# Chunked attention: cross scores as two matmuls a head, and the causal mask added by VectorE in PSUM

### Which function is being tuned?

```python
g = sigmoid(x @ Wg.T + bg)
q = rms_norm(x @ Wq.T) * qk_gain          # by head, DK = 128
k = rms_norm(x @ Wk.T)
v = x @ Wv.T
# n chunks of C = 64
scores = einsum('bhntd,bhnsd->bhnts', q, k) / sqrt(DK)
attn = softmax(where(tril(C, C), scores, -inf))
y_in = einsum('bhnts,bhnsd->bhntd', attn, v)
kv = einsum('bhntd,bhnte->bhnde', k, v)
gamma = exp(sum(log(g), over the chunk))
# over the chunks: yc = q_n @ state;  state = state * gamma_n + kv_n
y = (y_in + y_cross).reshape(...) @ Wo.T
```

### Which lines change?

The scores of a chunk are no longer preceded by a matmul that writes the mask into the bank; the first head's matmul opens the bank, and VectorE adds the mask, in place in PSUM, before it looks for the maximum. The mask stays in float32 and is broadcast over the heads. The cross scores of one head are two matmuls of 192 and 64 columns, both with 128 rows of keys, where there were three (128 columns with 128 keys, twice 64 columns with 64 keys). Half of the rows that the new matmuls write in the outer blocks are read by nobody, and the views that read the bank move by one block.

```diff
-        between, mask = k.sb("between", [P, 3, P]), k.sb("mask", [P, H, CHUNK], BF16)
+        between, mask = k.sb("between", [P, 3, P]), k.sb("mask", [P, CHUNK])
...
-                    for h in range(H):
-                        nc.vector.tensor_copy(mask[:, h, :], rm[:, :])
...
                 bank = small[D_BANK[tb]]
-                nc.tensor.matmul(bank[:, :], c.ident_b[:, :], mask[:, :, :], start=True, stop=True, skip_group_check=True)
                 for h in range(H):
                     for half in range(2):
                         t = slice(tb * P + half * CHUNK, tb * P + (half + 1) * CHUNK)
                         last = nc.tensor.matmul(bank[half * CHUNK:(half + 1) * CHUNK, h * CHUNK:(h + 1) * CHUNK], qt[:, h, t],
-                                                kt[:, h, t], start=False, stop=True, skip_group_check=True)
+                                                kt[:, h, t], start=h == 0, stop=True, skip_group_check=True)
...
                 for hh in range(2):
                     h, at = 2 * p + hh, hh * SEQ
-                    nc.tensor.matmul(bank[:, at:at + P], kt[:, h, 0:P], qt[:, h, P:SEQ], start=hh == 0, stop=True,
+                    nc.tensor.matmul(bank[:, at:at + 192], kt[:, h, 0:P], qt[:, h, CHUNK:SEQ], start=hh == 0, stop=True,
                                      skip_group_check=True)
-                    nc.tensor.matmul(bank[0:CHUNK, at + P:at + 192], kt[:, h, 0:CHUNK], qt[:, h, CHUNK:P], start=False, stop=True,
-                                     skip_group_check=True)
-                    last = nc.tensor.matmul(bank[0:CHUNK, at + 192:at + SEQ], kt[:, h, P:192], qt[:, h, 192:SEQ], start=False,
+                    last = nc.tensor.matmul(bank[:, at + 192:at + SEQ], kt[:, h, P:SEQ], qt[:, h, 192:SEQ], start=False,
                                             stop=True, skip_group_check=True)
...
-                                     small[X_BANK[p]][0:CHUNK, :].rearrange("p (h b t) -> p h b t", h=2, t=CHUNK)[:, :, 2:4, :],
+                                     small[X_BANK[p]][0:CHUNK, :].rearrange("p (h b t) -> p h b t", h=2, t=CHUNK)[:, :, 0:4:3, :],
...
                 scores = small[D_BANK[tb]][:, :].rearrange("p (h s) -> p h s", s=CHUNK)
+                nc.vector.tensor_tensor(scores, scores, mask[:, :].unsqueeze(1).to_broadcast([P, H, CHUNK]),
+                                        ALU.add).then_inc(masked, 1)
+                hold(dve, masked, u + 1)
                 nc.vector.tensor_reduce(top[tb][:, :], scores, AX.X, ALU.max).then_inc(top_ready, 1)
...
-                far = small[X_BANK[p]][:, :].rearrange("p (h b t) -> p h b t", h=2, t=CHUNK)[:, :, 0:2, :]
+                far = small[X_BANK[p]][:, :].rearrange("p (h b t) -> p h b t", h=2, t=CHUNK)[:, :, 1:3, :]
```

More of the change, by code:

```diff
@@ L996, in chunked_attention @@
             rq, rk, rv = (ks.sb(f"raw{n}", [P, WIDTH]) for n in "qkv")
-            rm, wo, wvt = ks.sb("rawm", [P, CHUNK]), ks.sb("wo", [P, H, P]), ks.sb("wvt", [P, H, P])
+            wo, wvt = ks.sb("wo", [P, H, P]), ks.sb("wvt", [P, H, P])
             b_turn, b_m = ks.bank("b_turn", 2), ks.bank("b_m", 2)
@@ L1006, in _ @@
                     for dst, name in ((rq[:, :], "wq"), (rk[:, :], "wk"), (wg[:, :], "wg"), (bg[:, :], "bg"), (gain[:, :], "gain"),
-                                      (between[:, :, :], "between"), (rm[:, :], "mask")):
+                                      (between[:, :, :], "between"), (mask[:, :], "mask")):
                         sp.dma_start(dst, w[name]).then_inc(loaded, 16)
@@ L1055, in chunked_attention @@
         PT_BANK, D_BANK, X_BANK = (0, 1), (2, 0), (1, 2, 0, 1)
+        masked = k.sem("masked")
         (presets, xs_high, xs_ready, qk_done, raw_ready, sq_ready, ss_ready, root_ready, inverted, rms_ready, nd_ready,
```

### What did one profiled run look like?

One profiled execution on the slowest core, in us unless ns is written; L12 is line 12 of the kernel. 1 busy time (PEld: TensorE's weight loads), 2 busy tenths in 40 slices (PEclk: granted clock), 3 DMA queues, 4 the chain that ended last, 5 costly groups with the idle time before them and its releaser, 6 DMA issues. The chain is left out here.

```text
span 4654.5 us, 85716 instructions
## 1 busy us (share of the span) xinstructions
PE 4143.9 (89%) x30558; PEld 3087.4 (66%) x30558; DVE 2463.8 (53%) x4069; ACT 2458.3 (53%) x5381; POOL 1242.6 (27%) x1311
## 2 busy tenths in 40 slices
PE   4999876999999999786999986999979999999977
PEld 3666544777777776453777763777758888888844
DVE  4666563444444444434555644444435666666655
ACT  2555545666666666553455544444444555555544
POOL 2322201333333333101333320000004444444400
PEclk9999988999999999897999997999988999999989
DMA  3444300000000000002677750000000000000000
GB/s 110 129 123 124 85 2 28 1 1 1 2 1 1 2 1 2 10 0 57 168 181 179 180 132 25 1 0 0 1 21 1 2 1 1 2 1 2 1 5 36
DMA packets 200317, 188.70 MB, mean 41 GB/s; under 512 B 37529, under 2 KB 196840, under 8 KB 199162
## 3 DMA queue, kind: packets, MB, share of 16 engines
q1 hardware_dynamic: 196864, 182.53, 15.2%
q10 hardware_dynamic: 3072, 1.05, 0.1%
HBM read 104.71 MB, written 63.96 MB: 36 GB/s over the span
## 5 line engine op out<-in xcount | busy, mean ns | idle before, releaser
L352 ACT ACTIVATE l1a_probs<-l1a_scores,l1a_top 128x128 f32<-128x128 f32 (+1 forms) x1024 | 423.4, 428 | 5.9 <-DVE l1a_top L395 5.9
L1775 ACT ACTIVATE l2a_pt<-l2a_s_t 128x512 f32<-128x512 f32 x384 | 229.4, 603 | 275.4 <-PE l2a_s_t L1648 275.3
L890 PE MATMUL l2f_b_h<-l2f_act,l2f_wh 128*128 128x512 f32 x1536 | 364.4, 398 | 6.6 <-DVE l2f_act L975 5.3
L445 POOL TENSOR_TENSOR l1a_probs<-l1a_probs,l1a_inv 128x256 f32<-128x256 f32 x256 | 156.8, 613 | 726.0 <-DVE l1a_inv L401 726.0
L890 PEld LDWEIGHTS l2f_b_h<-l2f_act,l2f_wh 128*128 128x128 f32 x1536 | 290.3, 189 | 78.2 <-DVE l2f_act L975 5.7
L1775 ACT ACTIVATE l0a_pt<-l0a_s_t 128x512 f32<-128x512 f32 x384 | 229.7, 600 | 205.5 <-PE l0a_s_t L1648 203.9
L344 ACT ACTIVATE l1a_qk<-l1a_b_p 128x512 f32<-128x512 f32 x256 | 152.9, 597 | 332.3 <-PE l1a_b_p L265 332.3
L1422 POOL TENSOR_TENSOR l3a_raw<-l3a_raw,l3a_rms 128x1024 f32<-128x1024 f32 x64 | 184.7, 2904 | 432.9 <-DVE l3a_rms L1305 432.9
L447 POOL TENSOR_TENSOR l1a_probs<-l1a_probs,l1a_inv 128x512 f32<-128x512 f32 x256 | 266.2, 1040 | 0.0
L1932 POOL TENSOR_SCALAR_AFFINE_SELECT l2a_pt<-l2a_pt 128x512 f32<-128x512 f32 x256 | 162.4, 635 | 375.4 <-ACT l2a_pt L1775 375.4
L1417 POOL TENSOR_TENSOR l3a_sq<-l3a_raw 128x1024 f32<-128x1024 f32 x128 | 239.5, 1891 | 5.9 <-ACT l3a_raw L1230 5.9
(11 more groups left out here) (330 smaller groups left out, 10542.9 us busy)
## 6 DMA issues: line engine op xcount, KB each, us to landing
l2a_dqk<-l2a_qk SPq DMA_DIRECT2D x64, 512.0 KB, 4.1
l2a_qz<-l2a_dqk SPq DMA_DIRECT2D x192, 128.0 KB, 3.5
l2a_kz<-l2a_dqk SPq DMA_DIRECT2D x96, 256.0 KB, 4.4
l0a_qz<-l0a_dq SPq DMA_DIRECT2D x128, 96.0 KB
l0a_kz<-l0a_dk SPq DMA_DIRECT2D x32, 384.0 KB
l0a_dq<-l0a_qk SPq DMA_DIRECT2D x32, 256.0 KB, 2.4
l0a_dk<-l0a_qk SPq DMA_DIRECT2D x32, 256.0 KB, 2.7
l2a_o_c<-l2a_o_raw SPq DMA_DIRECT2D x128, 64.0 KB, 2.5
```

The source lines that it names most:

```text
L352: last = nc.scalar.activation(probs[n % KEPT][:, hh, cols], scores[n % 2][:, hh * BANK + cols.start:hh * BANK + cols.stop], ACT.Exp, bias= ...
L445: nc.gpsimd.tensor_tensor(kept[:, :, 0:HALF], kept[:, :, 0:HALF], scale[:, 0, :].unsqueeze(2).to_broadcast([P, 2, HALF]), ALU.mult)
L890: last = nc.tensor.matmul(b_h[m % 2][:, :], wh[layer_n][wi][:, (m * M + kt) * P:(m * M + kt + 1) * P], act_out[layer_n][xi][:, kt, :], sta ...
L1775: nc.scalar.activation(pt[m % PT][:, u, :, :], s_t[n % 2][:, :].rearrange("p (h t) -> p h t", h=4), ACT.Exp, scale=a.scale).then_inc(exp_r ...
```

### How fast was the old version?

| | |
|---|---|
| measured time, median of 3 | 4670.02 us |
| the profiled execution's own time | 4656.18 us |
| span of its trace | 4654.5 us |
| mean granted TensorE clock | 0.953 |
| TensorE busy in the span | 4143.9 us, 89% |
| VectorE busy | 2463.8 us, 53% |
| ScalarE busy | 2458.3 us, 53% |
| GpSimd busy | 1242.6 us, 27% |

### What was predicted before the run?

TensorE, always with work in the chunked stage, was taken as the bound; of 2.7 us freed a batch about 0.3 us is kept, 10 us in 32 batches, giving 4660 us, between 4645 and 4677.

### Faster or slower?

The kernel needs nearly the same time, 0.36% more.

The kernel takes 4677.26 us (median of 20 runs, 4651.46 to 4699.66), against 4662.08 us before (20 runs of the same comparison, 4647.11 to 4674.18). The ratio is 1.0036, with a 95% interval of 1.0021 to 1.0051: it is slower by about 17 us by the ratio, and not faster by 10.

The account below looks back on a forecast made before the run.

Parts of the forecast that it names:

- The path without the clock: Chunked stage: the fourth pair of cross scores waits for ScalarE's first near copy and starts near 4311.7, as late as before.
- 2.7 us of work a batch: TensorE, chunked stage: mask matmuls and switches give 0.64 us, shorter cross scores 2.1 us; 87 us in all, mostly not kept.
- the wait: TensorE, ahead of the fourth pair of cross scores: the first three pairs finish by 4309.4, then over 2 us idle.
- The terms: Chunked stage: claimed sizes of a head of cross scores (0.55 us), a VectorE pass (0.69 us) and the batch's gain (0.3 us).
- A head of cross scores: TensorE, chunked stage: 0.55 us instead of 0.81, from a wide matmul of 0.35 us and a 64-column one of at most 0.2.
- An in-place add in PSUM: VectorE, ahead of the second subtraction: two more passes a batch, 0.69 us each.
- What a batch keeps: Chunked stage: the fourth pair shorter by 0.5 us, less 0.1 us and a block-size switch: about 0.3 us, 10 us in 32 batches.
- the clock after the pause: TensorE, steady part of the chunked stage: granted clock 1.00 over 840 us before; no fall was forecast after the idle time.
- The slower side: In-place add in PSUM takes 1.0 us, not 0.69, the copy comes 0.6 us later still: 4680 us; chance of slower 0.19.

### Why was the prediction wrong?

**The main cause.** The change makes the kernel slower because it opens a pause of 2.22 us on TensorE in every batch of the chunked stage, and after every second pause the granted clock is at 0.50 for 3.4 us. Such a batch lasts 29.6 us; an undisturbed one lasts 28.4 us, and each batch before the change 28.57. The stage, from its first to its last score block, takes 884.0 us before and 896.1 us after. The same kernel with five idle matmuls in the pause keeps the clock at 1.00, and its stage takes 876.4 us: the fifteen stretches at half clock cost 19.7 us, or 1.3 us each (a disturbed and an undisturbed batch take 58.0 us together, two batches with the pause filled 56.7). Without them the stage would be 7.6 us shorter than before; with them it is 12.1 us longer. The timed runs show 15 us by the medians and 17 by the ratio; the rest is not accounted for.

**The path without the clock: right.** The prediction said that 2.7 us of work a batch leave TensorE and that most of this would be lost, as the fourth pair of cross scores must wait for ScalarE's first copy, which the two added VectorE passes push back. That is what the trace shows: the copy starts 3.1 us after VectorE's second subtraction, as before; the wait, put at over 2 us, is 2.22; and the fourth pair starts 9.0 us after the first scores, as before.

**The terms: nearly right.** A head of cross scores was put at 0.55 us and takes 0.55; its two matmuls, put at 0.35 and 0.2, take 0.38 and 0.17. An in-place add in PSUM was put at 0.69 us and takes 0.69 (median 694 ns). What a batch keeps was put at 0.3 us, and with the pause filled it is 28.57 - 28.35 = 0.22 us. Ten microseconds were forecast from it, and 4660 us in all; the stage of the kernel with the pause filled gives 7.6.

**The step that failed: the clock after the pause.** The prediction noted a granted clock of 1.00 before and an idle time of over 2 us a batch after, and carried the clock over unchanged, with no term for a fall. The runs show 0.50 for 3.4 us after every second pause, 19.7 us in all, about twice the gain that was forecast. The slower side that the prediction named was a dearer add, with 4680 us. The measured 4677.26 us is nearly that, but by coincidence: the add cost what was forecast. The steady part before could say nothing on how the clock takes a pause, as TensorE was busy in all of its 840 us. Other stages of the same trace show TensorE with idle time. Windows of the kernel before:

```profile
900.00:1200.00 300.00, 289.36 (x2253) 211.65 (x2250) 141.05 (x353) 191.57 (x704) 113.81 (x144) 1.00 0.01 1
...
2400.00:2700.00 300.00, 276.77 (x2602) 221.19 (x2599) 177.68 (x252) 154.84 (x287) 96.72 (x151) 0.96 0.77 181
...
3000.00:3300.00 300.00, 279.74 (x1176) 219.65 (x1175) 136.93 (x204) 138.35 (x214) 0.00 (x0) 1.00 0.00 0
```

With 10.6 of 300 us idle the clock is 1.00, with 23.2 idle it is 0.96, and with 20.3 idle it is 1.00 again. The forecast pause of over 2 us in 28.5 is a share between the last two. So these rows could not decide the matter, but they show that a clock of 1.00 was not to be taken for granted. The prediction did not draw on them.

**How the two halves share it.** With the two-matmul cross scores alone the kernel takes 4619.46 us, 0.9907 of before (0.9886 to 0.9928), and a batch 27.2 us. With VectorE's mask alone it takes 4668.4 us, not told apart from before (0.9985 to 1.0027), and a batch 28.70 us. So the mask looks harmless alone, at 0.13 us a batch, but on top of the new cross scores it costs 28.35 - 27.18 = 1.17 us, and the clock besides. The 28.35 us are a batch of the kernel with the pause filled. In the old order the chain through VectorE and ScalarE had slack against 6.46 us of cross scores; the shorter cross scores use that slack up, and the two passes then lie on the path.

**Why two matmuls are so much shorter than three.** Both forms stream 256 columns a head. In a row, 128*128 and 128*64 are the block of the array that the matmul uses. The matmuls of one head in the timeline before, and those of one head after:

```profile
4309.21 0.49 PE L1136 MATMUL l3a_small<-l3a_qt,l3a_kt 128*128 128x128 f32 x2
4309.63 0.33 PE L1138 MATMUL l3a_small<-l3a_qt,l3a_kt 128*64 128x64 f32 x2
4309.79 0.28 PE L1140 MATMUL l3a_small<-l3a_qt,l3a_kt 128*64 128x64 f32 x2
4310.00 0.38 PE L1136 MATMUL l3a_small<-l3a_qt,l3a_kt 128*128 128x128 f32 x1
```

```profile
4299.97 0.55 PE L1134 MATMUL l3a_small<-l3a_qt,l3a_kt 128*128 128x192 f32 x2
4300.35 0.33 PE L1136 MATMUL l3a_small<-l3a_qt,l3a_kt 128*128 128x64 f32 x2
4300.52 0.38 PE L1134 MATMUL l3a_small<-l3a_qt,l3a_kt 128*128 128x192 f32 x1
```

From start to start a head takes 0.79 us before and 0.55 us after. Before, 128 columns and the step to the smaller block take 0.42 us, and 64 columns take 0.16 us in the smaller block and 0.21 us with the step back. After, in one block size, 192 columns take 0.38 us and 64 columns 0.17. So both matmuls ahead of a change of block take longer than their columns explain. How the 0.24 us are shared between the two changes and the third matmul is not shown; no run took the changes away alone. The Trainium skill, "TensorEngine Tiling (Array Packing)", section "Key Properties", says that changing the tiling mode drains TensorE. By that rule, the trace agrees: 128 columns and a change of mode take 0.42 us where 192 columns without one need 0.38.

### What carries over to other kernels?

Where TensorE's granted clock can fall after a pause, freed time that turns into a pause can cost more than what is kept of it (here 19.7 us of stage time against 7.6); when a forecast says "it idles for 2 us in each round", look for what the clock does after a pause of that size, and if no row shows it, widen the range to the slow side. Take halves of a change apart: the new cross scores alone are worth 43 us here, and the mask on VectorE takes all of it back. Before work is moved from a full engine to an emptier one, ask whether the emptier one's result is what the full one waits for.

### What was not expected of the hardware?

Idle work made a stage faster: five matmuls of about 0.4 us a batch, whose result nobody reads, shortened it from 896.1 us by 19.7, and two of them by 20.8, the same within the stage's opening. The clock did not follow TensorE's busy time in proportion: in the same loop it stayed at 1.00 with a single pause of 0.8 us between matmuls a batch (the mask on VectorE alone) or of 1.2 us (two idle matmuls), went to 0.50 in every second batch with one of 2.1 us (the change), and in 11 of the batches with two of 1.0 and 0.9 us (the change with ScalarE's first copy ahead of its square root).
